# Sorted expert tiles dealt to two lanes, one for each of two sets of weight buffers

## What was changed

The tile that stands at step t of the walk is no longer the t-th in the order of the experts. With `NLANE` = 31, step t takes place t/2 if t is even and place 31 + (t-1)/2 if t is odd, for t below 62; the last 17 steps take their own place. `NW` becomes 2, so that even steps use one set of buffers and odd steps the other. The place is worked out once, at the start of the kernel, by seven VectorE instructions on 128 x 1 values, and takes that of `pid` in the table of tiles.

```diff
+    NLANE = (PAIRS - 1) // 2
...
-    NW = 3
+    NW = 2
...
-            then(V.tensor_scalar(r_le[:, :], ends[:, :], pid[:, 0:1], None, ALU.is_le))
+            then(V.tensor_scalar(r_le[:, :], ends[:, :], place_of[:, 0:1], None, ALU.is_le))
...
-            V.tensor_tensor(r_x4[:, 0:1], pid[:, :], r_s[:, :], ALU.subtract)
+            V.tensor_tensor(r_x4[:, 0:1], place_of[:, :], r_s[:, :], ALU.subtract)
...
+                half_, rest, at, tail, off = lane
+                V = nc.vector
+                dve.wait_ge(s["dve_init"], 4)
+                then(V.tensor_scalar(lane_i[1][:, :], pid_i[:, :], 1, None, ALU.arith_shift_right))
+                then(V.tensor_copy(half_[:, :], lane_i[1][:, :]))
+                then(V.scalar_tensor_tensor(rest[:, :], half_[:, :], -2.0, pid[:, :], ALU.mult, ALU.add))
+                then(V.scalar_tensor_tensor(at[:, :], rest[:, :], float(NLANE), half_[:, :], ALU.mult, ALU.add))
+                V.tensor_scalar(tail[:, :], pid[:, :], float(2 * NLANE), None, ALU.is_ge)
+                then(V.tensor_tensor(off[:, :], pid[:, :], at[:, :], ALU.subtract))
+                then(V.scalar_tensor_tensor(place_of[:, :], off[:, :], tail[:, 0:1], at[:, :], ALU.mult, ALU.add))
```

More of the change, by code:

```diff
@@ L226, in vit_tower @@
         pid = sb("pid", [P, 1])
+        lane_i = [None, sb("lane_i", [P, 1], i32)]
+        lane = [sb(f"lane{k}", [P, 1]) for k in range(5)]
+        place_of = sb("place_of", [P, 1])
         step4 = sb("step4", [P, TT, TOPK])
@@ L284, in vit_tower @@
                  "m_sc0 m_sc1 m_sc2 m_sc3 ld_p0 ld_p1 ld_p2 ld_p3 ld_p4 ld_p5 ld_p6 ld_p7 c_first c_out c_gated "
-                 "out_done ld_b1 pe_b1 dve_b1 r_hot").split()
+                 "out_done dve_lane ld_b1 pe_b1 dve_b1 r_hot").split()
         s = {n: sem(n) for n in names}
@@ L1262, in _, with lanes, then @@
             last.then_inc(s["dve_init"], 1)
+            def lanes():
+                made = [0]
+                def then(ins):
+                    made[0] += 1
+                    ins.then_inc(s["dve_lane"], 1)
+                    dve.wait_ge(s["dve_lane"], made[0])
+                half_, rest, at, tail, off = lane
[8 more added lines that the diff above has]
+                then(V.scalar_tensor_tensor(place_of[:, :], off[:, :], tail[:, 0:1], at[:, :], ALU.mult, ALU.add))
+            lanes()
             dve.wait_ge(s["pe_wf"], 1)
```

## The computation

```python
logits = jnp.einsum('bld,ed->ble', x, Wr)                 # x: 16 x 256 tokens of 192, 16 experts
probs = jax.nn.softmax(logits, axis=-1)
top_p, top_idx = jax.lax.top_k(probs, 2)
gating = jnp.sum(jax.nn.one_hot(top_idx, 16, dtype=probs.dtype) * top_p[..., None], axis=-2)
...
# for each expert e: W1e 192 x 768, W2e 768 x 192
h = jax.nn.gelu(jnp.einsum('bld,df->blf', x, W1e) + b1e, approximate=False)
out = jnp.einsum('blf,fd->bld', h, W2e) + b2e
y = y + ge[..., None] * out
...
return x + y
```

## Where the time went without the edit

| | before |
|---|---|
| median of 3 runs | 858.05 us (855.87 to 860.21) |
| profiled execution | 857.42 us, span 855.6 us |
| PE busy | 708.3 us (83%) |
| DVE busy | 455.5 us (53%) |
| ACT busy | 371.8 us (43%) |
| POOL busy | 350.8 us (41%) |
| chain that ended last | PE 56%, issue 13%; L442 20%, L454 19% |
| moved by DMA | 129.42 MB |

### Profiler output for the unedited kernel

The page is one execution under the profiler, slowest core; times in us unless marked ns, Lnnn a source line. Parts: engine busy times, 40 slices in busy tenths (PEclk is TensorE's granted clock), DMA queues, the critical chain, the costliest instruction groups (busy, mean ns, idle before and its releaser), DMA issues.

```text
span 855.6 us, 22648 instructions
## 1 busy us (share of the span) xinstructions
PE 708.3 (83%) x7828; PEld 601.8 (70%) x7828; DVE 455.5 (53%) x1293; ACT 371.8 (43%) x890; POOL 350.8 (41%) x534
## 2 busy tenths in 40 slices
PE   0785799999999999988438799999789978888980
PEld 0663567767777667766328699989689878877980
DVE  7101447887888887886643344434333333333338
ACT  0232267766666666667213333434233332333344
POOL 7752224577777777776741122222121211111220
PEclk9995599999999999999658999999999999999995
DMA  7618433434444444440814938376998787688349
GB/s 194 126 35 227 100 85 84 102 110 120 118 113 109 117 116 105 109 105 27 215 56 119 248 117 219 96 185 168 261 233 210 208 219 204 166 218 222 107 147 331
DMA packets 120314, 129.42 MB, mean 151 GB/s; under 512 B 17569, under 2 KB 110754, under 8 KB 119906
## 3 DMA queue, kind: packets, MB, share of 16 engines
q1 hardware_dynamic: 111506, 107.91, 49.9%
q0 software_dynamic: 8720, 20.36, 8.0%
HBM read 144.15 MB, written 32.34 MB: 206 GB/s over the span
## 4 chain that ended last, share of the span: by engine, by line
PE 56%; issue 13%; DVE 12%; POOL 9%; DMA 3%; SPq 3%; ACT 2%; POOLq 1%; DVEq 0%; ACTq 0%
PE BK L442 20%; PE BK L454 19%; PE BK L705 4%; PE BK L790 3%; POOL slot_rows L1607 3%; PE BK L831 2%; POOL rs L1556 2%; DVE negmax L1320 2%; PE BK L810 2%; POOL hr L1596 1%; PE BK L842 1%; DVE hr L581 1%; PE BK L757 1%; DMA level_patches<-pixels 1%; PE BK L430 1%
## 5 line engine op out<-in xcount | busy, mean ns | idle before, releaser
L476 ACT ACTIVATE pixels<-BK,b1t 128x128 f32<-128x128 f32 x474 | 131.3, 376 | 261.1 <-PE BK L442 261.1
L592 POOL DMA_INDIRECT pair_rows<-shared x79 | 76.0, 962 | 314.9 <-DVE shared L558 310.7
L442 PE MATMUL BK<-shared 64*128 64x128 f32 x2844 | 178.1, 275 | 28.9 <-issue 26.5
L442 PEld LDWEIGHTS BK<-shared 64*128 64x128 f32 x2844 | 171.5, 189 | 36.7 <-issue 33.9
L454 PE MATMUL BK<-shared,pixels 64*128 64x192 f32 x1896 | 175.0, 327 | 13.8 <-issue 9.2
L454 PEld LDWEIGHTS BK<-shared,pixels 64*128 64x128 f32 x1896 | 155.9, 186 | 15.8 <-issue 11.6
L1320 DVE TENSOR_REDUCE negmax<-BK 128x6 f32<-128x1536 f32 x64 | 112.4, 1757 | 24.7 <-PE BK L810 23.4
L1111 ACT ACTIVATE shared<-BK 128x1536 f32<-128x1536 f32 x64 | 92.8, 1450 | 7.5 <-PE BK L831 7.1
L543 DVE TENSOR_TENSOR shared<-shared 128x1 int32<-128x1 f32 x79 | 12.6, 160 | 146.6 <-PE BK L430 146.6
L1607 POOL DMA_INDIRECT slot_rows<-xr,adr x64 | 64.8, 1013 | 36.5 <-issue 13.7
L556 DVE TENSOR_TENSOR shared<-BK,shared 128x192 f32<-128x192 f32 x79 | 28.3, 358 | 90.4 <-PE BK L454 89.4
(11 more groups left out here) (199 smaller groups left out, 1039.3 us busy)
## 6 DMA issues: line engine op xcount, KB each, us to landing
shared<-ew SPq DMA_DIRECT2D x164, 288.0 KB
shared<-ew SPq DMA_DIRECT2D x82, 576.0 KB
shared<-qk_parts SPq DMA_DIRECT2D x112, 96.0 KB
shared<-slot_rows SPq DMA_DIRECT2D x79, 104.0 KB, 3.8
shared<-eb SPq DMA_DIRECT2D x82, 96.0 KB
qk_parts<-shared SPq DMA_DIRECT2D x32, 192.0 KB, 2.0
shared<-qk_parts SPq DMA_DIRECT2D x16, 288.0 KB
shared<-pair_rows SPq DMA_DIRECT2D x9, 384.0 KB, 8.1
```

Of the source, the lines that this page charges most:

```text
L442: last = nc.tensor.matmul(H[p][h * HC + c], w1h[w][rows, (k + h) % NK, c * P:(c + 1) * P], xtT[p][rows, k, :], start=(c == 0 and k == 0), ...
L476: last = nc.scalar.activation(hT[p][:, c * P:(c + 1) * P], H[p][c], ACT.Gelu, bias=b1t[:, c, t:t + 1])
L592: nc.gpsimd.indirect_dma_start(pair_d, bass.IndirectOffsetOnAxis(t_dst[:, t:t + 1], 0), ysum[t % NB][:, :], None).then_inc(s[f"m_sc{t % NB ...
```

## Expected

TensorE sets the expert stage's pace at 4.14 us a tile, with some 48 us of stalls waiting for weights. 858 - 48 + 12 = 822, with late reads 824 us; 8 in 10 between 808 and 842 us.

## Measured

The kernel now needs 3.9% less time.

| | before | after |
|---|---|---|
| median | 859.02 us of 4 runs | 824.31 us of 4 runs (823.58 to 826.12) |
| span of the profiled execution | 855.6 us | 821.7 us |
| expert stage, start of the first product to end of the last | 382.4 us | 347.2 us |
| from there to the end of the span | 22.9 us | 25.0 us |

The ratio is 0.9605, with a 95% interval from 0.9572 to 0.9637: 34.7 us less.

What follows compares the result with a forecast made beforehand.

Steps and rivals of the forecast that it cites:

- The size of the waits before: Expert stage before: 382.4 us less 79 x 4.14 (327.1 us) and about 7 us for its ends leaves some 48 us of stalls.
- The reads: Expert weights in the stage: some 20 reads instead of some 42, as each lane gets its own set.
- Why a read costs time: TensorE's issue waits, 30.8 us after 490 us, come where DMA engines are full (1.04 at 247 GB/s): waits for weights.
- The cost of the shorter lead: Reads released 6.1 us before use, where it was 10.2; 12 us of stalls stay, a little more for late reads.
- a lone change of expert fits: Change in one lane: 590 KB take 2.4 us, with issue and latency some 4.5 us, within the 6.1 us lead.
- about six places: Both lanes changing side by side, or in the last 17: 2.56 MB take 10.4 us for 8.3, about 2 us each.
- reads that start late: Weight reads in the stage: a little more time stays for them, moving the sum from 822 to 824 us.
- the term for issue and landing: Read of 590 KB before a product: 2.4 us by 247 GB/s, some 4.5 us with issue and latency.
- strongest way to a slower kernel: Lead missed by 1.5 us for each half of 20 sets: 60 us of stalls for 48, 870 us; slower 0.03.
- What follows the last tile: The stretch behind the expert stage's last tile stays as it was.
- The sum: Whole kernel: 858 - 48 + 12 = 822 us, with late reads 824 us.

## Looking back

### Why the prediction was right

**The main cause.** The kernel became 34.7 us faster (824.31 for 859.02 us) because TensorE waits less for weights. With one set of buffers to a lane an expert is read about once: 18 reads in the stage in place of 41, by the bytes of the hardware queue and by the loads that SyncE's rows show as done. With all reads suppressed, the stage before shrinks from 382.4 to 333.4 us and the stage after from 347.2 to 331.9. So the reads cost 49.0 us before and 15.3 us after; 35.2 us of the stage are gone.

**The size of the waits before** was forecast from the time of an undisturbed tile: 79 tiles of 4.14 us, and about 7 us for the ends, against 382.4 us, so some 48 us. Measured 49.0, or 50.5 without one slow product (3.74 us for 2.28) that only the kernel without reads in the old order had. The reads were forecast at 20 for 42, measured 18 for 41.

**Fewer reads, not the order of the tiles.** With two sets in the old order, 28 reads, the kernel took 841.54 us, about half of the gain without any lanes. With the lanes' order but three sets, 67 reads, it took 940.71 us, the DMA engines full at 232 GB/s. Time follows the number of reads across these four kernels.

**Why a read costs time** was told by half. The forecast said: the stalls come where the DMA engines are full, so they are waits for the bytes of the weights. Most of them do come there, but not all. In the kernel before:

```profile
780.00:790.00 10.00, 8.24 (x124) 8.01 (x126) 2.87 (x10) 3.17 (x12) 1.91 (x2) 1.00 0.85 224
```

In these 10 us TensorE works 8.24 us, the DMA engines' share is 0.85, and a first product at 786.17 us waits 1.61 us. What the forecast left out is the engine that issues the reads. In the kernel before a step of SyncE's loop took 3.63 to 4.03 us where it read nothing and 5.17 to 7.32 us where first and second weights were read, with 4.14 us of TensorE's work to a tile, and SyncE waited 0.6 us between 450 and 820 us. A set read thus cost SyncE at least 5.17 - 3.63 = 1.5 us, and some 2.0 us where its first and second weights fell into two steps that read nothing else (4.7 and 4.6 us in the median, where a quiet step took 3.7). So 23 sets less are 35 to 46 us less work for it. That is an estimate from these rows, and it is at least as large as the 35.2 us by which the stage shrank. So bytes and SyncE's time are both large enough, and how the gain divides between them is not shown.

**The cost of the shorter lead.** After the change a read may start when the product two tiles back has ended, 6.1 us before its use, where it was 10.2. The prediction put the cost of a read's issue and landing at some 4.5 us, so that a lone change of expert fits. It allowed 12 us for about six places, where changes stand side by side or in the last 17 tiles, and 2 us for reads that start late. Measured 15.3 us, of which the profile puts 10.8 down to waits for issue. That lone changes fit was only partly so. The products at 504.94, 535.27 and 704.81 us wait 1.30, 1.07 and 0.59 us, each at a change in one lane only (the pair of first-weight reads took SyncE's queue 1.5 to 2.04 us for these tiles and 0.54 to 0.59 us, as skipped ones do, for the tiles beside them; at 535.27 us the same lane had also changed two tiles before). The four longest waits of the last 17 tiles sum up to 4.4 us. The step that failed there is the term for issue and landing. The read in front of 504.94 us was released at 496.98 us (the end of the product at 494.78). It was issued only at 499.13, since SyncE was still busy with earlier tiles, and the product started 5.8 us after that: 8.0 us in place of 4.5.

**What showed it.** With the row loads moved from SyncE to ScalarE the kernel took 815.70 us. With the same loads left on ScalarE but an address load and a 2 KB load given back to SyncE for each tile, it took 823.23 us. Taking the addresses earlier in SyncE's program only moved the waits from one product to the other (824.32 us). With three lanes and three sets, where the lead is long, moving the row loads gave 7.5 us as well (811.59 for 819.05 us). The Trainium skill's page "DMA: Bandwidth & Descriptors", under "Issuing engines are not separate DMA queues", says that issuing from more engines saves only the time of issuing, and that this is usually small beside the transfer. The trace agrees: the bytes are the same (98.74 MB), and a load of 106 KB takes 0.35 us of SyncE's queue and landed after 3.8 us in the kernel before. But SyncE also loads the address that each needs, and it had no time to spare, so that the small saving in each of 79 tiles was worth some 7 to 8 us.

**That the lead matters** is shown by three lanes with three sets: 819.05 us. With one more tile of waiting put before each read, and nothing else changed, the kernel took 834.22 us (nearly 1 us of the difference is a product at half pace). The forecast's strongest way to a slower kernel, that every read misses the shorter lead by 1.5 us, rests on this mechanism; it is real, but with 18 reads in place of 41 it could not outweigh what they gave.

**What follows the last tile** was said to stay. It grew by 2.1 us, from 22.9 to 25.0. With two sets SyncE's wait for the last tile's buffer ends one tile later, and the loads of the scattered rows stand behind it: they started 7.75 us before the last product's end with three sets, 3.60 us with two.

**The sum.** Forecast were 48 us less for the reads before and 14 more for what is left of them (12 and 2). Measured were 50.5 less and 15.3 more, 2.1 more behind the last tile, and a stage that started 0.8 us sooner: 33.9 us less in the profiled executions, where the forecast had 34. The misses cancel. That 824 us was hit more closely than its terms is luck; the terms themselves were off by 1 to 3 us.

**Left open.** A read that is skipped saves bytes and SyncE's time at once. The kernel before with its row loads on ScalarE, which would give SyncE room at equal bytes, was not run, so how its 49 us divide between the two is not known. In favour of the bytes speak the full DMA engines (share 1.04 at 247 GB/s from 470 to 490 us) in many stretches of its stalls; in favour of SyncE's time speaks that it waited for nearly nothing in the stage.

### What to carry to other kernels

Where tiles of one weight follow each other and the buffers are taken in turn, the same weight is read once for each set; give each set a run of its own before adding sets. Then count two things for the reads that are left: the time from the release of a buffer to its next use, and the time that the issuing engine needs for one tile, because an engine that just keeps up catches up slowly after a tile that costs it more. If it waits for nothing in a whole stage, suspect its time as well as the bytes. Suppressing the transfers in both kernels gives the floor that tells how much either thing can still be worth.

### What was not expected of the hardware

- Skipped transfers are cheap, not free, for the engine that issues them: in the kernel after two first-weight reads took 0.54 to 0.92 us of SyncE's queue when skipped and 1.49 to 2.04 us when done, and another 1.5 us or so per tile lie between the bias read and the next read (1.44 us from 510.78 to 512.22 us), where the registers are loaded.
- The clock does not answer to waits in a way that one row foretells. In the kernel with addresses taken early the product at 535.78 us took 3.91 us after a wait of 1.89 us; from 535 to 540 us the granted clock was 0.66 in the mean, so at the lower of its two levels (1.2 and 2.4 GHz) for a part of these 5 us, and 1.00 on both sides. Waits of up to 1.46 us in the kernel after were followed by products of 2.28 us, at full clock. So was a wait of 2.33 us with three lanes and the short lead, so the length of the wait alone does not settle it.
- The first product of the second tile took 2.28 us in some kernels and 3.7 to 4.1 us in others, with a mean clock of 0.50 for 0.57 to 0.67 between 450 and 456 us, though the code up to there is nearly the same. A difference of about 1.5 us between two such kernels means nothing.
